# Attention layers 1 and 2: SyncE's look at the normalised rows one pass later, ids and own rows loaded an iteration ahead

## What was changed

In SyncE's slot, the load of the node rows `Y` moves one pass later (a lag of 1), and so does the store of the normalised rows with its wait (a lag of 4, as that of the store of result rows). `inputs`, the loads of ids and own rows, keeps its place. Seen from the other engines, SyncE's pass k now waits for the last stages of their pass k-1, where it waited for those of pass k, and holds the loads of ids and own rows of iteration k, but of node rows of iteration k-1.

```diff
                 def slot(j, k):
                     at_lap(inputs, j, k)
                     for u in groups:
-                        at_lap(lambda n, k, j: load_x1(n, k, j, u), j, k)
+                        at_lap(lambda n, k, j: load_x1(n, k, j, u), j, k, 1)
                     for u in groups:
-                        at_lap(lambda n, k, j: store_fin(n, k, j, u), j, k, 3)
+                        at_lap(lambda n, k, j: store_fin(n, k, j, u), j, k, 4)
                     at_lap(store_rows, j, k, 4)
 
                 laps(sp, slot, 4)
```

## What the kernel has to compute

```python
def gat_conv(x, src, dst, n, W, att_src, att_dst, bias, concat):
    xp = (x @ W).reshape(n, H, C)
    a_src = jnp.einsum('nhc,hc->nh', xp, att_src)
    a_dst = jnp.einsum('nhc,hc->nh', xp, att_dst)
    e = jax.nn.leaky_relu(a_src[src] + a_dst[dst], NEG_SLOPE)
    m = jax.ops.segment_max(e, dst, num_segments=n)
    ex = jnp.exp(e - m[dst])
    s = jax.ops.segment_sum(ex, dst, num_segments=n)
    out = jax.ops.segment_sum(xp[src] * (ex / s[dst])[:, :, None], dst, num_segments=n)
...
h = jax.nn.relu(gat_conv(x, src, dst, n, W1, as1, ad1, b1, True))
h = jax.nn.relu(gat_conv(h, src, dst, n, W2, as2, ad2, b2, True))
x = _layernorm(x + gat_conv(h, src, dst, n, W3, as3, ad3, b3, False))
...
return jax.nn.relu(jnp.concatenate([h, agg], axis=1) @ U1 + c1) @ U2 + c2
```

## Where the time went without the edit

| what | value |
|---|---|
| median of 3 runs | 5680.61 us (5663.51 to 5696.22) |
| profiled execution, its own time | 5683.19 us |
| profiled execution, span | 5681.4 us |
| PE, DVE, ACT, POOL busy over the span | 75%, 60%, 47%, 55% |
| layer 1, first to last turn of own rows (`a_pT`) | 1217.9 to 2235.1 us |
| layer 2, first to last load of own rows (`a_dst`) | 2331.6 to 3111.4 us |
| 1380 to 2230 us (39 passes of layer 1) | PE busy 554.19 us, granted clock 0.81, 125 GB/s |
| 2470 to 3110 us (39 passes of layer 2) | PE busy 548.68 us, granted clock 0.76, 168 GB/s |
| SyncE's wait for ACT's normalised rows, both layers | 1448.1 us, 98 times, longest 34.3 us |

### One profiled run, no edit

One profiled execution on the slowest core, in us unless ns is written; L12 is line 12 of the kernel. 1 busy time (PEld: TensorE's weight loads), 2 busy tenths in 40 slices (PEclk: granted clock), 3 DMA queues, 4 the chain that ended last, 5 costly groups with the idle time before them and its releaser, 6 DMA issues. The chain is left out here.

```text
span 5681.4 us, 104061 instructions
## 1 busy us (share of the span) xinstructions
PE 4289.1 (75%) x27824; PEld 3601.6 (63%) x27824; DVE 3394.8 (60%) x12196; ACT 2694.1 (47%) x5450; POOL 3130.7 (55%) x3164
## 2 busy tenths in 40 slices
PE   4689999946666666488888466555999979888886
PEld 3588899936555565477777344335999965444443
DVE  4366666644444444466666577777666656555664
ACT  2356676635454555255555344443666643333332
POOL 1467777773333332454444376634665647777776
PEclk9799999978788888577777677777999989999998
DMA  7999977734444444365555488863655533333331
GB/s 105 182 291 315 313 224 227 223 114 128 124 126 125 130 121 121 104 174 164 172 162 169 128 238 225 221 176 106 185 181 183 170 127 104 95 92 95 96 96 61
DMA packets 871015, 907.99 MB, mean 160 GB/s; under 512 B 193677, under 2 KB 601301, under 8 KB 870720
## 3 DMA queue, kind: packets, MB, share of 16 engines
q1 hardware_dynamic: 681776, 746.88, 43.9%
q0 software_dynamic: 88576, 156.29, 10.5%
q10 hardware_dynamic: 100368, 1.61, 1.6%
HBM read 482.26 MB, written 430.59 MB: 161 GB/s over the span
## 5 line engine op out<-in xcount | busy, mean ns | idle before, releaser
L947 POOL DMA_INDIRECT a_src<-table,k_src_i x392 | 383.6, 978 | 610.5 <-DVEq L1301 502.2
L1891 POOL TENSOR_TENSOR c_z<-c_sd,c_al 128x512 f32<-128x512 f32 x392 | 437.7, 1149 | 384.6 <-DVEq L1989 200.6
L947 POOL DMA_INDIRECT a_src<-table,k_gsrc_t_i x392 | 388.4, 991 | 389.7 <-DVEq L1301 279.5
L606 POOL DMA_INDIRECT d_xd<-in_x,k_dst_i x392 | 371.6, 948 | 316.1 <-issue 121.8
L1558 POOL DMA_INDIRECT w_src<-table,k_gsrc_i x392 | 374.6, 956 | 190.4 <-issue 100.9
L2161 POOL DMA_INDIRECT out_rows<-e_fin,k_first_i x392 | 387.4, 988 | 128.8 <-issue 118.6
L611 POOL DMA_INDIRECT table<-k_slot,k_mapped_i x392 | 383.1, 977 | 130.6 <-issue 130.6
L2154 POOL DMA_INDIRECT e_src<-table,k_gsrc_i x392 | 380.7, 971 | 119.5 <-issue 118.6
L1913 PE MATMUL c_pm<-k_W,c_zT 128*128 128x128 f32 x3136 | 420.6, 278 | 0.0
L1913 PEld LDWEIGHTS c_pm<-k_W,c_zT 128*128 128x128 f32 x3136 | 387.9, 195 | 0.0
L1018 PE MATMUL a_pT<-k_ident,a_dst 128*128 128x128 f32 x392 | 91.0, 377 | 371.2 <-DMA a_dst<-slot_x 371.2
(11 more groups left out here) (455 smaller groups left out, 12469.2 us busy)
## 6 DMA issues: line engine op xcount, KB each, us to landing
table<-d_r SPq DMA_DIRECT2D x196, 288.0 KB
table<-a_r SPq DMA_DIRECT2D x98, 576.0 KB, 4.2
table<-d_r SPq DMA_DIRECT2D x196, 272.0 KB
d_xin<-in_x SPq DMA_DIRECT2D x196, 256.0 KB
table<-d_x SPq DMA_DIRECT2D x196, 256.0 KB
a_ids<-edge_dst_row SPq DMA_DIRECT2D x98, 512.0 KB, 6.6
w_own<-table SPq DMA_DIRECT2D x98, 288.0 KB
a_dst<-table SPq DMA_DIRECT2D x49, 544.0 KB
```

The costliest lines, as they stand in the source:

```text
L606: g.indirect_dma_start(xd[i][:, t, :], None, A["x"][:, :], bass.IndirectOffsetOnAxis(ap=K["dst_i"][:, n * MG + t:n * MG + t + 1], axis=0)) ...
L947: g.indirect_dma_start(S[i][:, t, :], None, rows[:, :], bass.IndirectOffsetOnAxis(ap=idx[:, col:col + 1], axis=0)).then_inc(arrived[i], 16)
L1891: nc.gpsimd.tensor_tensor(z[b][t][:, :, :], sd[i][:, t, :].unsqueeze(1).to_broadcast([P, H, P]), al[b][:, t, :].unsqueeze(2).to_broadcast( ...
```

## Timing with the edit

Run time went down by 5.6%.

The kernel after takes 5358.13 us, the median of 4 runs (5354.25 to 5373.84), against 5681.2 us for the kernel before (4 runs, 5663.51 to 5696.22). The ratio is 0.9438, with a 95% interval of 0.9405 to 0.9471: about 323 us less, just under the forecast range of 5370 to 5530 us.

A forecast was written before the change was run, and what follows sets the result against it. The prediction took layer 1 to be bounded by SyncE's late issue of own rows; savings of 196 us there and 54 us in layer 2, about 250 us rounded to 240 us, gave 5440 us, range 5370 to 5530 us.

The forecast's parts named there:

- the new ring: Layer 1 after the change: result-row store, node rows' issue and landing, ScalarE's last stage; about 17.8 us a pass, saving 196 us.
- TensorE's wait for own rows bounds layer 1: Layer 1: SyncE issues own rows only after ScalarE's normalised rows; TensorE waits 7.2 us of each 21.8 us pass.
- Both waits go: Waits for ids and own rows vanish when issued a pass earlier; alone that leaves passes of 14.6 and 14.9 us.
- Of layer 2's wait most comes: Layer 2: of VectorE's 1.5 us a pass waiting for ids and own rows, 1.1 us is saved, 54 us.
- The discount for the ring: Layer 2: only 1.1 of the 1.5 us a pass of waiting counted as saved, with fewer stages behind the transposes.
- The sum of 250 us: Both layers: 196 us from layer 1 and 54 us from layer 2, rounded to 240 us.
- The standstill only moves: TensorE waits at node rows' transposes instead, low clock behind; passes 21 and 18 us, about 5720 us; chance of slower 0.04.

## Afterwards

### Why the prediction was wrong: the path was right, the new ring was sized from one slow pass

The main cause of the 323 us: SyncE, which issues all of these loads in program order, used to wait for ScalarE's normalised rows ahead of issuing the next ids and own rows. TensorE then stood still until the own rows landed, 371.2 us over layer 1, of which 63.0 us are the layer's first load. One pass of layer 1 before:

```profile
1804.38 1.64 ACT L1191 ACTIVATE a_y<-a_y,a_rstd 128x128 f32<-128x128 f32 x4
...
1806.18 0.36 SPq L992 DMA_DIRECT2D out_rows<-a_y  x1
...
1808.71 0.41 SPq L972 DMA_DIRECT2D a_dst<-slot_x  x1
...
1816.87 1.11 PE L1018 MATMUL a_pT<-k_ident,a_dst 128*128 128x128 f32 x4 [5.53 <-DMA a_dst<-slot_x]
...
1826.41 1.64 ACT L1191 ACTIVATE a_y<-a_y,a_rstd 128x128 f32<-128x128 f32 x4
```

The normalised rows are done at 1806.02, SyncE issues their store and then the own rows, TensorE turns these 8.2 us after their issue, and the next normalised rows are done at 1828.05, 22.0 us after the last. The waits of the kernel before over layer 1, then over layer 2 (total us, times, longest):

```profile
PE a_pT L1018 <- DMA a_dst<-slot_x: 371.2, 46, 63.0
...
DVE a_same L1228 <- DMA a_ids<-edge_dst_row: 35.4, 25, 3.4
DVE a_ml L1233 <- DMA a_dst<-table: 35.1, 32, 1.9
```

With SyncE's wait one pass later the own rows are there in time: TensorE's wait for them is down to the layer's first load, 59.2 us. Layer 1 got 240.7 us shorter, and layer 2 63.6 us, from VectorE's first use of own rows to its last. Moving the own rows alone gave 202 us, all of it in layer 1 (209.4 us); moving the ids alone gave nothing (5691 against 5689 us).

Point by point:

- "TensorE's wait for own rows bounds layer 1": right, by those two runs. VectorE's wait for ids in layer 1 was as regular (140.1 us in 39 passes) but off the path. With the own rows early and the ids late it stayed at 3.8 us a pass while the layer fell from 1017.2 to 807.8 us; what held back the last 31 us, down to 776.5 us, is not told apart.
- "Both waits go, and a new ring through the node rows takes part of it back": right. After the change TensorE waits for node rows in 35 passes of layer 1, 42.2 us in all. With the node rows issued ahead of the other loads that wait vanished, and the time fell again, from 0.9438 to 0.9278 of the kernel before.
- "The new ring takes 17.8 us a pass": this is the step that failed. Over 39 passes of the kernel after it takes 16.4 us, against 21.8 us for a pass before, so 5.4 us a pass came where 4.0 us were forecast. Over the whole layer, whose first passes gained less, 241 us came in place of 196 us. The term most off is the 6.8 us from the node rows' transposes to the end of ScalarE's last stage: after the change it is 5.8 us in the mean, and 5.2 us in 21 of the 39 passes. It was read from one pass of before in which eight multiplications near the end took 2.02 us; where they take 1.09 us, as in the next pass of the same trace, the term is 5.7 us. The mean over 38 passes of that trace is 5.9 us, which would have given a ring of 16.9 us. The other is the landing of the node rows, set at 8.2 us; from issue to use they took 7.8 us. The remaining two held: 2.5 us for the 2.6 us from the issue of the store to that of the node rows, and 0.25 us for the 0.2 us of release, which was an estimate.
- "Of layer 2's wait most comes, 1.1 us a pass": nearly right; 1.3 us came, 63.6 us in place of 54. The waits for ids and own rows, 70.5 us over the layer, went but for 4.1 us, and the node rows held TensorE for 10.2 us. The discount for the ring had no row behind it, so that it came out so near is in part luck.
- The sum of 250 us was rounded down to 240 us, and the span shrank by 325.0 us, 85 us more. Of these, 45 come from the ring of layer 1, 10 from layer 2, 10 from the rounding, and 21 lie outside the two layers. The measured time lies 12 us below the forecast range, so without those 21 us, for which no run shows a cause, it would have come out just inside.
- "The standstill only moves, and the stages behind it run at the low clock": this did not come about; the granted clock of layer 1 rose from 0.82 to 0.90. That the clock is on the path was seen in the kernel before with TensorE kept busy by idle transposes during its wait: with no load moved its one run was 43 us faster. There a pass begun at the high clock (2.4 GHz) took 19.9 us in the mean, one begun at the low clock (1.2 GHz) 21.5 us. How much of the 323 us the clock made is not told apart.

### What to carry to other kernels

A wait in the engine that issues the loads holds every load behind it in its program: look at what the issuer waits for just ahead of a load that others stand still for, and move the wait back or the load forward. Then close the next ring in numbers before trusting the sum of the waits, from several passes and not from one: in one pass of the kernel before four transposes took 1.11 us right behind the standstill and 0.60 us in the middle of the pass, so the terms of a ring change with the clock at which they were read. Measure a stretch between instructions that the change does not move: by its own loads, which moved a pass ahead, layer 2 looked 80 us shorter, and by their use it was 64 us. In the order of one queue, put the small load that is needed first ahead of the large ones that are needed a pass later; here that took the kernel from 5358 to 5277 us.

### What was not expected of the hardware

The landing of a transfer depended more on what was queued ahead of it than on its size: the 256 KB of node rows took 7.8 us behind 1 MB of ids and own rows and 3.8 us ahead of them, while the ids went from 6.2 to 6.8 us and the own rows from 7.9 to 7.5 us. The Trainium skill, in "DMA: Bandwidth & Descriptors", section "Queues, rings and completion order", says that each DMA engine takes the descriptors of one ring in order, and that completion need not follow that order. The trace fits the first part, by the 7.8 and 3.8 us; the second shows in no run here.

In layer 2 issuing the node rows first removed 10.2 us of TensorE's recorded waits and took 43.7 us off the layer. The granted clock rose from 0.79 to 0.85 with it; that this is the cause was not tried.
